# Two-layer decoder on one core: the third maximum step of a unit between the two tiles' value products, and fewer dummy products

### Which function is being tuned?

```python
def _L0_xattn_ref(x, context, Wq, Wk, Wv, Wo, bo):
    q = (x @ Wq).reshape(B, Nq, HEADS, DIM_HEAD)          # HEADS = 8, DIM_HEAD = 64
    k = (context @ Wk).reshape(B, context.shape[1], HEADS, DIM_HEAD)
    v = (context @ Wv).reshape(B, context.shape[1], HEADS, DIM_HEAD)
    sim = jnp.einsum('bihd,bjhd->bhij', q, k) * SCALE
    attn = jax.nn.softmax(sim, axis=-1)
    out = jnp.einsum('bhij,bjhd->bihd', attn, v)
    return out.reshape(B, Nq, HEADS * DIM_HEAD) @ Wo + bo
...
def bitnet_linear(x, W, b):
    w_scale = jnp.maximum(jnp.mean(jnp.abs(W)), 1e-05)
    qW = jnp.sign(W) * (jnp.abs(W) > 0.5 * w_scale).astype(W.dtype)
    i_scale = jnp.maximum(jnp.max(jnp.abs(x)), 1e-08) / 127.0
    qx = jnp.clip(jnp.round(x / i_scale), -128.0, 127.0)
    return jnp.einsum('...i,oi->...o', qx, qW) * (w_scale * i_scale) + b
...
avg_img = jnp.mean(image_embeds, axis=1, keepdims=True)
concatenated = jnp.concatenate([fused, jnp.broadcast_to(avg_img, (b, s, e))], axis=-1)
h = jax.nn.relu(bitnet_linear(concatenated, W_f1, b_f1))
return bitnet_linear(h, W_f2, b_f2)
...
x = _layernorm(x + _L0_xattn_ref(...)); x = _layernorm(x + _L0_ffn_ref(...)); x = _layernorm(x + _L1_attn_ref(...))
x = _layernorm(x + _L1_xattn_ref(...)); x = _layernorm(x + _L1_ffn_ref(...))
```

### What was edited?

In a unit with three maximum steps the last step is taken from its place behind the second tile's scores, and is issued after the value products of the previous unit's tile 0, ahead of those of tile 1. Items for bank 5 that stood behind the step now stand ahead of it. The instruction streams of ScalarE and VectorE are left as they are. Three `keep_busy` calls are shortened: 18 to 16 products ahead of the second layer norm's transposes, 10 to 5 after the last product of the experts, 44 to 13 ahead of the products of W_f1.

```diff
                     if len(tiles_of(i)) > 1:
                         scores(hf, i, 1)
-                    max_steps(p, last)
+                    if not mid:
+                        max_steps(p, last)
                     for x in ITEMS[p][s]:
                         if x[0] != "v" and not inside(x):
                             bank5(x)
                     before = divmod(unit_no(hf, i) - 1, NU)
-                    if before[0] >= 0:
-                        for b in tiles_of(before[1]):
-                            values(*before, b)
+                    for b in tiles_of(before[1]) if before[0] >= 0 else []:
+                        values(*before, b)
+                        if b == 0 and mid:
+                            max_steps(p, last)
                     for x in ITEMS[p][s]:
                         if x[0] == "v":
                             bank5(x)
...
             project_out(2 * PAIRS - 1)
-            keep_busy(18, 3)
+            keep_busy(16, 3)
             to_fm(2, 0, 2)
...
             down(BLK + 1, 3, 1, stop=True)
-            keep_busy(10, 3)
+            keep_busy(5, 3)
             e.wait_ge(S("moe_fm"), 1)
...
             ins.then_inc(S("lat_ps"), 1)
-            keep_busy(44, 2)
+            keep_busy(13, 2)
             e.wait_ge(S("avg_q"), 1)
```

### What did one profiled run look like?

How to read it: one execution, slowest core, us unless ns; L and a number is a source line. 1 busy time by engine, 2 the same in 40 slices (tenths; PEclk the granted TensorE clock), 3 DMA queues, 4 the chain that set the end, 5 groups by cost and what they waited for, 6 DMA issues and landing times.

```text
span 1667.9 us, 27024 instructions
## 1 busy us (share of the span) xinstructions
PE 1543.9 (93%) x9078; PEld 556.9 (33%) x9096; DVE 1286.4 (77%) x2306; ACT 1121.9 (67%) x1531; POOL 502.0 (30%) x490
## 2 busy tenths in 40 slices
PE   5878999999999999999999998899997979899986
PEld 3413223333333333333332323344444612222223
DVE  4798888778887778887789898877775666777765
ACT  6687777767877767877767786655553369676543
POOL 6302333434533434434400010345441012233100
PEclk8758999999999999999999999999999979999999
DMA  4000000000100000000010000111100000000000
GB/s 132 7 1 6 1 1 1 1 2 8 50 11 1 1 2 3 1 1 11 20 33 1 1 1 9 46 44 45 47 24 1 1 1 1 1 1 1 1 13 13
DMA packets 14833, 22.78 MB, mean 14 GB/s; under 512 B 1990, under 2 KB 11766, under 8 KB 14710
## 3 DMA queue, kind: packets, MB, share of 16 engines
q1 hardware_dynamic: 14710, 21.22, 4.5%
HBM read 20.69 MB, written 0.52 MB: 13 GB/s over the span
## 4 chain that ended last, share of the span: by engine, by line
PE 65%; issue 14%; DVE 10%; POOL 6%; ACT 4%; POOLq 0%; DMA 0%; DVEq 0%; ACTq 0%; SPq 0%
PE PS L2109 21%; PE PS L2095 14%; PE PS L2450 5%; POOL WRK L717 5%; PE PS L2141 5%; DVE KNB L1332 3%; PE PS L2437 3%; PE PS L1962 2%; PE PS L1954 2%; PE PS L2058 2%; DVE WRK L1382 2%; PE PS L2479 2%; PE PS L1936 1%; ACT KNB L918 1%; DVE QS L1388 1%
## 5 line engine op out<-in xcount | busy, mean ns | idle before, releaser
L1332 DVE CUSTOM_DVE_ANT_0 KNB<-PS,KNB 128x512 f16<-128x512 f32 (+2 forms) x500 | 338.6, 690 | 159.5 <-PE PS L2141 114.6
L1382 DVE TENSOR_TENSOR WRK<-WRK 128x768 f32<-128x768 f32 (+3 forms) x400 | 426.9, 1067 | 14.4 <-ACT WRK L898 7.2
L898 ACT ACTIVATE WRK<-PS 128x1024 f32<-128x1024 f32 (+1 forms) x408 | 400.9, 1022 | 52.0 <-PE PS L2095 44.9
L691 POOL TENSOR_TENSOR WRK<-WRK 128x256 f32<-128x256 f32 x300 | 282.1, 940 | 398.3 <-ACT WRK L898 396.3
L2109 PE MATMUL PS<-WRK,V 128*64 128x512 f32 (+1 forms) x1632 | 395.6, 605 | 0.0
L918 ACT ACTIVATE KNB<-PS 128x512 f16<-128x512 f32 (+2 forms) x306 | 180.7, 590 | 99.3 <-PE PS L2141 99.2
L2283 PE MATMUL PS<-WRK,KNB 128*128 128x512 f16 x828 | 188.6, 382 | 7.4 <-POOL WRK L717 2.7
L2109 PEld LDWEIGHTS PS<-WRK,V 128*64 128x64 f32 (+1 forms) x1632 | 99.2, 136 | 194.1 <-issue 159.4
L2095 PE MATMUL PS<-KNB,KB 64*128 64x512 f16 (+1 forms) x1224 | 156.4, 378 | 0.0
L2095 PE MATMUL PS<-Q,KB 64*128 64x512 f16 (+1 forms) x1224 | 152.6, 377 | 0.0
L1119 ACT ACTIVATE WRK<-PS 128x1024 f32<-128x1024 f32 x100 | 102.5, 1025 | 51.2 <-PE PS L2437 47.8
(11 more groups left out here) (375 smaller groups left out, 1844.9 us busy)
## 6 DMA issues: line engine op xcount, KB each, us to landing
V<-in_moe_w_dram SPq DMA_DIRECT2D x44, 192.0 KB, 2.4
KNB<-in_ctx_fm_dram SPq DMA_DIRECT2D x6, 384.0 KB, 7.9
X<-in_ctx_fm_dram SPq DMA_DIRECT2D x12, 192.0 KB, 2.4
CTX<-in_ctx_fm_dram SPq DMA_DIRECT2D x6, 384.0 KB, 3.9
BW<-in_bit_w_dram SPq DMA_DIRECT2D x1, 960.0 KB, 10.0
PWK<-in_pair_w_dram SPq DMA_DIRECT2D x4, 192.0 KB, 2.4
XT<-in_x_fm_dram SPq DMA_DIRECT2D x1, 512.0 KB, 4.3
X<-in_x_tm_dram SPq DMA_DIRECT2D x1, 512.0 KB, 11.4
```

What stands on the lines that cost most here:

```text
L691: e.tensor_tensor(total, total, part, ALU.add).then_inc(S("acc_pool"), 1)
L898: e.activation(PR[0:r, u % 2, b, :], bank(2 * b, 2 * b + 2, slice(0, r)), ACT.Exp).then_inc(S("exp"), 1)
L1332: return e.tensor_tensor_reduce(diffs, sums, diffs, 0.5, NEG, ALU.add, ALU.max, accum_out=out)
L1382: e.tensor_tensor(total, total, part, ALU.add).then_inc(S("acc"), 1)
```

### How long did it take before?

| | before |
|---|---|
| median of 3 runs | 1668.39 us |
| the profiled execution's own time | 1669.67 us |
| its span | 1667.9 us |
| PE busy | 1543.9 us (93%) |
| DVE busy | 1286.4 us (77%) |
| ACT busy | 1121.9 us (67%) |
| POOL busy | 502.0 us (30%) |
| TensorE in the chain that ended last | 65% of the span |
| idle of PE before the steps' products (L2141) | 14.6 us, of it 10.0 us until a maximum of DVE |
| granted TensorE clock, mean | 0.96 |

### What happened to the run time?

The kernel needs nearly the same time, 0.35% less.

The changed kernel takes 1662.58 us (median of 9 runs, 1661.04 to 1665.33) against 1668.49 us before in the same series (9 runs, 1667.56 to 1672.37). The ratio is 0.9965 with a 95% interval of 0.9955 to 0.9974: 0.35% faster, 5.9 us by the medians. I had predicted 1658.0 us (1655 to 1662).

What follows compares the result with a forecast made beforehand. TensorE was taken to set the pace, in the tail held by its own dummy products. Sum: 1668.4 - 6.6 (tail) - 3.2 (moved step) - 0.6 (other cuts) = 1658.0 us, range 1655 to 1662.

Steps and rivals of the forecast that it cites:

- The tail: Ahead of the W_f1 products: 31 fewer dummies at 0.213 us each take 6.6 us off the end, nearly whole.
- The moved step: Units with three maximum steps: the third step's 0.44 us wait goes, 3 pairs x 3 units x about 0.35 = 3 us.
- nothing there: Units 31 and 41: a key product already fills the gap and the third step starts without a wait, so no gain.
- The two small cuts: The other two cuts remove 2 and 5 dummies: at most 1.5 us, of which 0.6 us is taken.
- The forecast's other side: Clock falls for W_f1 products; later maximum delays VectorE's queue 0.5 us in 15 units: 10 us eaten, about 1669 us; unlikely.
- a little of the gain: Next unit's first step, about 1.3 us after the third: its maximum takes nearly that long, so some may come back.

### Why was the prediction wrong?

The changed kernel is 5.9 us faster, and the main cause is the shorter row of dummies in the tail, which gives 6.7 us. The forecast missed its range because the other change, the moved step, was to give 3 us and cost 1 us.

**The tail was right.** The step: 31 fewer dummies at 0.213 us each take 6.6 us off a serial tail, because its next operand is ready at 1623.83 while TensorE works through dummies until 1630.95. Measured: 6.7 us less from the product that closes the attention's output, ahead of the dummies, to the first real product behind them (12.57 to 5.89 us). With this cut alone the kernel took 1661.00 us against 1668.88 us. The rest of the change nets almost nothing: 1.1 us lost and 0.8 us gained.

**The moved step was wrong, in sign.** Layer 0's attention runs in units, and in each of its first three pairs of heads five of them (11, 21, 31, 41 and 50) hold a third maximum step, the one that was moved. The step of the forecast: nine units lose their wait and gain 0.35 us each, 3 us in all, and units 31 and 41 change nothing. Measured: 1.07 us lost in layer 0, by the shifts of its 408 exponentials between the two traces. With the moved step alone and all dummies as before the time did not change (ratio 0.9999, 0.9989 to 1.0009). That error of about 4 us is nearly the whole distance from 1658.0 to 1662.58 us. It has three parts:

- The removal of the wait was sized well in units 11 and 21 (-0.36 us each in all three pairs) and too high in unit 50 (-0.18 us), where the step's row had a wait of 0.26 us and not of 0.44. Together 2.7 us.
- Splitting the value products is not free. The third step now stands between two blocks of them, and in unit 31 that costs 0.24 us of TensorE's time, with no wait in TensorE's rows: 2.02 us in two blocks against 1.87 us in one, and 0.09 us more behind the scores. Units 11 and 21 pay it too; their wait was worth 0.61 us (1.27 us from the scores to the third step where 0.66 would do), and 0.36 us is what is left. In unit 31 there was no wait, so it is pure loss. In unit 41 a hidden wait of 0.18 us for ScalarE's copy goes with it, and 0.07 us is left. The forecast's "nothing there" put at nothing a price that an order on TensorE has of its own.
- VectorE takes its work in one fixed order, and I looked only at the first step behind the moved one. The maximum of the third step comes 0.5 to 1.1 us later (units 21, 31 and 41 of the second pair, the shift of the traces against each other taken out), and an item of VectorE's own (a reduction over the context or the remainder of a key product, 0.41 to 0.69 us) and the sum (0.95 us) stand behind it. The next maximum is late in turn, and a step of the unit after waits: in unit 42 of the second pair 0.36 us for the maximum. With the items put ahead of that maximum, and the changed kernel's order on TensorE untouched, layer 0 took 2.2 us less and the kernel 1660.15 us. The Trainium skill, page "DVE: scalar operands, raw-bit mode, write accounting and state across instructions", section 5, calls the queue of this engine "one in-order queue"; the traces agree, since only units in which VectorE has another item behind the maximum gave their gain back.

Unit 42 after the change, from the timeline; the step at 563.09 is the one that waits:

```profile
560.16 0.69 DVE L1332 CUSTOM_DVE_ANT_0 KNB<-PS,KNB 128x512 f16<-128x512 f32 x1 [1.97 <-PE PS L2141]
...
560.78 0.69 DVE L1238 TENSOR_TENSOR KB<-PS,KB 128x512 f16<-128x512 f32 x1
561.04 0.39 PE L2141 MATMUL PS<-KNB 64*128 64x512 f16 x2
...
561.38 0.95 DVE L1382 TENSOR_TENSOR WRK<-WRK 128x768 f32<-128x768 f32 x1
...
562.25 0.68 DVE L1332 CUSTOM_DVE_ANT_0 KNB<-PS,KNB 128x512 f16<-128x512 f32 x1
...
563.09 0.39 PE L2141 MATMUL PS<-KNB 64*128 64x512 f16 x2 [0.36 <-DVE MXP L1332]
```

VectorE had sat idle for 1.97 us ahead of the maximum at 560.16, while the key remainder (L1238) stood behind it in its order, though ScalarE's copy, which it needs, was done at 559.47.

With the old place kept in units 31 and 41 alone, layer 0 gained 1.56 us and the kernel took 1658.78 us: these two units cost 2.6 us in three pairs. With the 1.1 us given back behind units 11 and 21, and the 2.7 us gained, that makes the loss of 1.07 us.

**The two small cuts.** The step: 7 dummies fewer, of which 0.6 us counts. Measured: 0.8 us, all of it from one of the two. The cut from 10 to 5 gave it: the transposes behind the experts came 1.95 us after the start of ScalarE's copy (1257.73 to 1259.68) and now 1.07 us (1259.61 to 1260.68), and the sum behind them keeps 0.83 us of it. All three kernels with 5 dummies there show this, 0.82 to 0.83 us, and the two others with 10 show 0.00. The cut from 18 to 16 gave nothing that can be seen: the second half of the transposed input comes 0.65 us later than before (1037.70 and 1038.35), exactly as the copy ahead of the cut does (1024.11 and 1024.76). No run had these two cuts alone; the figures are read from the traces.

**The forecast's other side came in one half.** It had two steps and was called unlikely. The first was that the clock falls for the large W_f1 products behind the dummies. It did not: all eight took 1.89 us after the cut, with the whole change and with this cut alone. The second was that the later maximum delays VectorE's queue by half a microsecond in all 15 units. This is the wait that the runs found, smaller and not everywhere: 2.2 us in all came back when VectorE's order was put right. So the forecast had named the mechanism, and left it out of its sum but for "a little of the gain".

In sum: -6.7 (tail) + 1.1 (moved step) - 0.8 (experts' dummies) = -6.4 us, where the medians give -5.9 us.

### What carries over to other kernels?

A product moved to fill a wait takes the consumer of its result along. Follow that consumer's engine in program order for a whole round, and see what stands behind it there; if it has work that does not need the moved product, put that work ahead. A block of products that is split has a price even where nobody waits, so move a step only in those rounds that have a wait larger than that. And a row of dummy products ahead of a real one should end where the operand arrives: compare the operand's end with the real product's start.

### What did the runs show of the hardware?

Two blocks of the fp32 value products took 0.15 us more than one block of the same products (2.02 against 1.87 us), with no wait in TensorE's rows. A block of 4 held the next product back by 1.01 us and a block of 8 by 1.87 us. So four more products took 0.86 us, and each of these blocks has 0.15 us on top. Ahead of a block it is another 0.09 us (0.75 us from the scores to it, 0.66 us from the scores to an fp16 step). The cause of either was not tried.

The granted clock differed between the traces where the code was the same, by amounts as large as the effects sought. Behind the experts the kernel before was granted 0.60 of full speed over four microseconds, so most of them were at 1.2 GHz, the lower of the two levels, and the changed kernel was granted 1.00, which is 2.4 GHz. Four fp32 products that took 3.28 us there before took 1.98 us after. The answers for 1268 to 1272 us (columns: stretch and its length, busy us and count of PE, PEld, DVE, ACT and POOL, then the granted clock, DMA share and GB/s), before:

```profile
1268.00:1272.00 4.00, 4.00 (x15) 2.47 (x14) 1.55 (x3) 1.41 (x3) 0.00 (x0) 0.60 0.01 2
```

After:

```profile
1268.00:1272.00 4.00, 4.00 (x23) 2.70 (x23) 1.81 (x4) 2.04 (x4) 0.00 (x0) 1.00 0.01 2
```

This was worth 1.6 us to the changed kernel's profile. It was not the change that gave it: the kernel with the tail's cut alone, whose code up to there is that of the kernel before, was granted 1.00 as well and passed this place 1.6 us faster. At the first products of the experts it was the other way round, 1.2 us. There, between 1044 and 1048 us, the kernel before was granted 0.76 of full speed and the changed one 0.50. The kernel with the moved step alone, which has all 18 dummies ahead of that place, was granted 0.50 too:

```profile
1044.00:1048.00 4.00, 4.00 (x11) 1.37 (x9) 3.59 (x15) 1.82 (x2) 0.00 (x0) 0.50 0.27 81
```

It lost 1.1 us at this place. And two other kernels with the cut to 16, the one with units 31 and 41 put back and the one with VectorE's order changed, lost nothing there (under 0.05 us). So the cut to 16 is not what lengthened it. The Trainium skill, page "TensorE: Matmul & The Clock Gate", section "What's actually happening", says that the window in which activity is judged is free-running, so that the same kernel sees different counts of slow products from run to run. These traces agree: the same code met slow stretches in them whose lengths differed by up to 1.6 us of time. Effects of 1 us in this kernel are read from the shifts of single instructions in the trace and not from the time.
